# Delta rule: level 6's pair in 32-column tiles, a gate function and the last growth in another order

## The chip, the cores and the metric

One core of a Trainium2 chip runs the whole program. A core has TensorE (matmuls; in the profile PE, its weight loads PEld), VectorE (DVE), ScalarE (ACT), GpSimd (POOL) and the queues that issue DMAs (SP among them). Each engine works through its own list of instructions in order; engines wait for each other by semaphores. The metric is the device time of one execution in microseconds (us).

## The reference

Four layers follow each other, each with a layer norm and a residual: a gated linear scan, a mixture of experts, a gated delta rule, and an FFN with a Hadamard transform. The change lies in the third. With 4 batches of 512 tokens, 16 heads and 128 channels per head, it computes for each head, after projections, short convolutions and gates:

```python
def step(S, inp):
    qt, kt, vt, gt, bt = inp
    S = S * jnp.exp(gt)[..., :, None]
    u = (vt - jnp.einsum('bhk,bhkv->bhv', kt, S)) * bt[..., None]
    S = S + kt[..., None] * u[..., None, :]
    ot = jnp.einsum('bhk,bhkv->bhv', qt, S)
    return (S, ot)
```

over the tokens one after the other; then a norm and a gate on the output and the sum over heads through Wo.

## The kernel before, in words

`stage_delta` works by steps: one step is one head and one batch (64 steps, n = 4 x head + b, b = 0 to 3). The 512 tokens of a step lie in TB = 4 tiles of P = 128. Within a tile the recurrence becomes a triangular matrix that has to be inverted, and this is done by doubling: level j (0 to 6) joins blocks of 2^j tokens to blocks of twice that size. Each level has

- `pair(j)` on TensorE: products of keys (and queries) of the right halves with keys of the left halves, into the bank `pa` (L1281 for levels 0 to 4, L1285 for level 5, L1289 for level 6; for level 6, 64 left tokens by 64 right tokens for two results, keys and queries, side by side);
- `mask_a` and `mask_aq` on VectorE: what is kept of `pa`, for the keys (L1520, at level 6 the plain copy L1522) and the queries (L1529, at level 6 L1531);
- `level_y` on TensorE (L1303, L1306), `keep_y` on ScalarE (copy out of PSUM, L1748, at level 6 L1751), `level_zt` on TensorE (L1318, L1321), `growT` on VectorE (L1544, at level 6 L1548), and `turn_m` on VectorE (L1537, at level 5 L1539), which transposes the grown inverse for the next level;
- `scale(j)` on GpSimd (L1892 for keys and queries of the right halves, L1895 for the left ones): multiplies the decays in for the next level. It waits for `pair(j)` and `pair(j+1)` waits for it.

The order of the work is written out by hand, engine by engine, in the function of each engine. Between the levels stand the state's products of the step before (`state_r`, `state_u`, `state_s`) and the projections of the next step (`project`), so that TensorE has work while the others handle a level. Near the end of a step, behind level 5, the next step n+1 begins: TensorE runs `pair(6, n)`, `grams(n1)` (L1250, L1255), `level_zt(5)`, `pair(0, n1)`, `out_mm(1)` (L1376), `turn_v` (L1262), `level_y(6)`, `turn_kq` (L1329), `level_zt(6)`, and then the new step's `level_y(0)` (L1303). `pair(0, n1)` writes `pa` again, so it waits until all masks of step n are done. VectorE in the same stretch runs the taps of the third convolution (L1466), the two masks of level 6, `gram_sums` (L1484), `growT(5)`, `turn_m(5)`, `stats` (L1491 to L1503), `begin_mt` (L1508), the masks of level 0 (L1520, L1529), `collect(0)` (two L1585: they add the output of two token tiles to the accumulator and free a bank that `state_u(0)` of the next step writes), `growT(6)`, and `collect(1)`. `level_y(0)` of the new step waits for that L1520; its `level_zt(0)` waits for ScalarE's `keep_y(0)` and for `growT(6)`. With b = 2 ScalarE and VectorE also split the next head's weights into two halves (L1689 to L1691 and L1473), since the step with b = 3 already projects for the next head; with b = 0 GpSimd scales the head's output weights (L1924) ahead of `scale(0, n1)`.

ScalarE's gate for the next step is a chain: `gate_input` (L1713), then `gate_log` 0, 1 and 2 (absolute value, exponential, logarithm: L1719, L1722, L1725), then VectorE's `softplus` (L1479), then ScalarE's `decays` (L1729). It stands between the `keep_y` and `keep_u` (L1771) of levels 0 and 1.

Of the kernel before, what the change touches and what calls it, by code (L numbers as in the profile page):

```python
# [15 lines left out]
P = 128  # L16
# [910 lines left out]
Q = 32  # L927
# [33 lines left out]
def stage_delta(nc, x, ident, banks, a):  # L961
# [16 lines left out]
    with ctx:  # L978
# [232 lines left out]
        def _(pe):  # L1211
# [54 lines left out]
            def pair(j, n, p):  # L1266
# [7 lines left out]
                for i in range(TB):  # L1274
# [11 lines left out]
                    else:  # L1286
                        t = i * P
                        out = pa[0:HALF, :].rearrange("p (s i t) -> p s i t", s=2, i=TB)[:, :, i, :]
                        mm = mmul(out, kQ[:, p, t:t + HALF], kqP[:, p, :, t + HALF:t + P], start=True, stop=True)  # L1289
                mm.then_inc(pairs, 1)  # L1290
# [167 lines left out]
        def _(dve):  # L1458
# [52 lines left out]
            def mask_a(j, n):  # L1511
                dve.wait_ge(pairs, 7 * n + j + 1)
                if j == 0:
                    dve.wait_ge(aq_begun, n + 1)
                else:
                    dve.wait_ge(masked, 14 * n + 14 + 2 * j)
                if j < HL:
                    src = pa[:, 0:256].rearrange("p (s i t) -> p s i t", s=2, i=TB)
                    mk = dense(mask[:, j, :].unsqueeze(1).to_broadcast([P, TB, Q]), j)
                    v.tensor_tensor(right(AT[:, j, :, :], j), dense(src[:, 0], j), mk, ALU.mult).then_inc(masked, 1)  # L1520
                else:
                    v.tensor_copy(A6[0:HALF, :, :], pa[0:HALF, 0:256].rearrange("p (i t) -> p i t", i=TB)  # L1522
                                  ).then_inc(masked, 1)

            def mask_aq(j, n, p):
# [4 lines left out]
                else:  # L1530
                    v.tensor_copy(AqT[0:HALF, p, :, HALF:P], pa[0:HALF, 256:512].rearrange("p (i t) -> p i t", i=TB)  # L1531
                                  ).then_inc(masked, 1)

# [42 lines left out]

            def collect(half, n, b):

                if half == 0:
                    dve.wait_ge(ca_s, 2 * n + 2)  # L1580
                dve.wait_ge(wo_mm, 2 * n + half + 1)
                for i in (0, 1):
                    t = 2 * half + i
# [23 lines left out]
            with dve.Fori(0, H) as h:  # L1607
                for b in range(B):
# [55 lines left out]
                    mask_aq(0, n1, q)  # L1664
                    collect(0, n, b)
                    growT(6, n, p)
                    if b1 == B - 1:
                        dve.wait_ge(proj[4], n1 + 1)
# [15 lines left out]
        def _(act):  # L1684
# [120 lines left out]
            with act.Fori(0, H) as h:  # L1805
                for b in range(B):
# [8 lines left out]
                    gate_log(0, n1)  # L1815
                    gate_log(1, n1)

                    keep_y(1, n)
                    gate_log(2, n1)
                    keep_u(1, n)  # L1820
# [388 lines left out]
```

## Time and profile before

| what | value |
|---|---|
| runs shown | 2523.21, 2527.87, 2531.66 us; median 2527.87 |
| profiled execution | 2526.36 us, of which 2524.4 from the first to the last instruction (the span) |
| mean granted TensorE clock | 0.957 |
| busy in the span | TensorE 2249.6 us (89%), VectorE 1725.4 (68%), ScalarE 1353.0 (54%), GpSimd 1179.7 (47%) |
| L1289, level 6's pair | 512 instructions, median 273 ns each |
| L1285, level 5's pair | 2048 instructions, median 219 ns each |

Every row further below is of that one profiled execution. In a row of the order of time the first number is the start in us from the span's start, the second the time from the first start to the last end of the instructions that the row merges (their count is behind the x). Matmuls are pipelined, so a row's second number is longer than the time until the next row starts. What stands in brackets is how long the engine was idle before, and which instruction ended that.

### The profile page before, as it was taken

How to read it: one execution, taken by the hardware profiler on the slowest of the kernel's cores; microseconds unless marked ns; L12 is line 12 of the kernel's file. 1: busy time of each engine (PE TensorE's matmuls, PEld its weight loads, DVE VectorE, ACT ScalarE, POOL GpSimd, SP SyncE). 2: the span in 40 equal slices, each digit the busy share in tenths (PEclk: the TensorE clock that was granted, in tenths of full speed). 3: DMA queues.
4: the chain of work that ended last, by engine and by line, in shares of the span. 5: the costliest groups of instructions: out<-in, count | busy, mean ns of one | idle time of the engine just before them, and what ended most of it. 6: DMA issues, size and time to landing. Idle time of an engine off the chain costs nothing. (4 is left out here: it accounts for less than half of the span.)

```text
span 2524.4 us, 96698 instructions
## 1 busy us (share of the span) xinstructions
PE 2249.6 (89%) x38442; PEld 1699.4 (67%) x38442; DVE 1725.4 (68%) x4482; ACT 1353.0 (54%) x3011; POOL 1179.7 (47%) x1478
## 2 busy tenths in 40 slices
PE   3869896799999999999999999999999999995796
PEld 2445574577777777777777777777777777774464
DVE  5773364677777777777776777777777777776412
ACT  2243114566666666666665666666666666664312
POOL 0002002566665665656655666556656666652100
PEclk9989997899999999999999999999999999997898
DMA  1067810000000000000000000000000000000001
GB/s 62 1 188 215 230 46 17 15 12 5 11 5 11 5 11 5 13 11 5 11 5 11 5 11 5 13 11 5 11 5 11 5 11 5 13 3 25 28 1 33
DMA packets 23797, 68.91 MB, mean 27 GB/s; under 512 B 6849, under 2 KB 16290, under 8 KB 19490
## 3 DMA queue, kind: packets, MB, share of 16 engines
q1 hardware_dynamic: 22690, 60.89, 7.9%
q8 instruction: 320, 5.24, 0.9%
q0 software_dynamic: 768, 2.62, 0.4%
q14 instruction: 19, 0.16, 0.0%
HBM read 58.78 MB, written 4.72 MB: 25 GB/s over the span
## 5 line engine op out<-in xcount | busy, mean ns | idle before, releaser
L1892 POOL TENSOR_TENSOR da_kqP<-da_kqP,da_dec 128x512 f32<-128x512 f32 x449 | 541.9, 1207 | 551.0 <-PE bank L1281 459.8
L1466 DVE SCALAR_TENSOR_TENSOR da_y<-bank,da_hc,da_y 128x511 f32<-128x511 f32 (+2 forms) x585 | 433.6, 741 | 11.1 <-ACT da_y L1695 4.1
L1236 PE MATMUL bank<-da_xs,da_w 128*128 128x512 f16 x1170 | 322.3, 386 | 0.0
L1895 POOL TENSOR_TENSOR da_kQ<-da_kQ,da_dec 128x256 f32<-128x256 f32 x449 | 305.9, 681 | 0.0
L1318 PE MATMUL bank<-da_MTs,da_Yf 64*64 64x32 f32 x6144 | 254.6, 222 | 44.4 <-ACT da_Yf L1748 22.0
L1520 DVE TENSOR_TENSOR da_AT<-bank,da_mask 128x128 f32<-128x128 f32 x385 | 110.5, 287 | 256.9 <-PE bank L1281 231.3
L1318 PEld LDWEIGHTS bank<-da_MTs,da_Yf 64*64 64x64 f32 x6144 | 220.0, 136 | 74.2 <-issue 65.1
L1771 ACT ACTIVATE da_U<-bank 128x128 f32<-128x128 f32 x260 | 72.1, 277 | 328.8 <-PE bank L1345 328.8
L1748 ACT ACTIVATE da_Yf<-bank 128x128 f32<-128x128 f32 x384 | 107.4, 280 | 250.4 <-PE bank L1303 250.2
L1303 PEld LDWEIGHTS bank<-da_M,da_AT 64*64 64x64 f32 x5120 | 176.8, 136 | 75.6 <-issue 52.5
L1303 PE MATMUL bank<-da_M,da_AT 64*64 64x32 f32 x5120 | 212.5, 224 | 0.0
L1871 POOL TENSOR_TENSOR da_dec<-da_dec 128x256 f32<-128x256 f32 (+6 forms) x455 | 140.7, 309 | 125.5 <-DVE da_S L1563 94.9
L1281 PE MATMUL bank<-da_kqP,da_kQ 128*32 128x32 f32 x10272 | 151.9, 199 | 12.5 <-issue 6.9
L1880 POOL TENSOR_TENSOR da_kqP<-da_kq,da_dec 128x1024 f32<-128x1024 f32 x65 | 157.1, 2418 | 9.9 <-ACT da_kq L1701 9.9
L1236 PEld LDWEIGHTS bank<-da_xs,da_w 128*128 128x128 f16 x1170 | 117.3, 100 | 55.2 <-issue 4.8
L1376 PE MATMUL bank<-da_wo,da_og 128*128 128x256 f32 x520 | 149.3, 411 | 0.6 <-issue 0.6
L1544 DVE TENSOR_TENSOR da_MTs<-da_MTs,bank 128x128 f32<-128x128 f32 x384 | 108.2, 282 | 58.3 <-PE bank L1318 58.2
L1537 DVE STREAM_TRANSPOSE da_M<-da_MTs 128x256 f32<-128x256 f32 x320 | 141.1, 441 | 4.4
L1281 PEld LDWEIGHTS bank<-da_kqP,da_kQ 128*32 128x32 f32 x10272 | 114.7, 112 | 27.7 <-issue 14.5
L1695 ACT ACTIVATE da_y<-bank,da_hc 128x512 f32<-128x512 f32 x195 | 132.5, 680 | 1.6 <-PE bank L1236 1.6
L1529 DVE COPY_PREDICATED da_AqS<-da_mask,bank 128x128 f32<-128x128 uint32 x385 | 120.0, 312 | 0.0
L1236 PE MATMUL bank<-da_fgs,da_w 128*128 128x512 f16 x390 | 113.1, 402 | 6.6 <-DVE da_w L1473 5.9
(304 smaller groups left out, 4763.0 us busy)
## 6 DMA issues: line engine op xcount, KB each, us to landing
ex_wgu<-in_ex_wgu SPq DMA_DIRECT2D x16, 1408.0 KB
ex_wd<-in_ex_wd SPq DMA_DIRECT2D x16, 704.0 KB
da_w_raw<-in_da_w SPq DMA_DIRECT2D x17, 512.0 KB, 3.2
da_wo_raw<-in_da_wo SPq DMA_DIRECT2D x17, 128.0 KB, 2.0
x<-in_x SPq DMA_DIRECT2D x1, 2048.0 KB, 8.2
ex_tab<-ex_xh SPq DMA_DIRECT2D x1, 2048.0 KB, 11.0
ff_w_raw<-in_ff_w SPq DMA_DIRECT2D x1, 2048.0 KB, 9.5
out_x<-x SPq DMA_DIRECT2D x1, 2048.0 KB, 7.5
```

Of the source, the lines that this page charges most:

```text
L1236: mm = mmul(out, w[:, pw, r, :], src[:, px, c, b * L:(b + 1) * L], start=i == 0 and (s >= 3 or c == 0), stop=i == 2 and (s >= 3 or c == KC ...
L1281: mm = mmul(dense(out[:, :, own], j), kQ[:, p, t], right(kqP[:, p, :, t], j), start=True, stop=True)
L1303: mm = mmul(dense(pY[c:c + HALF, i * Q:(i + 1) * Q], j), AT[c:c + HALF, j, i, :], left(src[c:c + HALF, i, :], j), start=True, stop=True)
L1318: mm = mmul(dense(pZT[c:c + HALF, i * Q:(i + 1) * Q], j), Yf[c:c + HALF, j, i, :], right(MTs[c:c + HALF, p, i, :], j), start=True, stop=True)
L1376: mm = mmul((pO if half else pS)[:, i * D:(i + 1) * D], og[:, t * P:(t + 1) * P], wo[:, :], start=True, stop=True)
L1466: v.scalar_tensor_tensor(out=y[:, s, k:L], in0=pj[s][:, 0:L - k], scalar=hc[:, s * TAPS + 3 - k:s * TAPS + 4 - k], in1=y[:, s, k:L], op0=A ...
L1537: v.transpose(out=M[:, :, :], in_=MTs[:, p, :, :]).then_inc(m_kept, 1)
L1695: s_.activation(y[:, s, :], pj[s][:, :], ACT.Identity, scale=hc[:, s * TAPS + 3:s * TAPS + 4]).then_inc(tap0[s], 1)
L1871: g.tensor_tensor(dec[:, p, tot_at(j + 1):tot_at(j + 2)], src[:, :, 0], src[:, :, 1], ALU.mult).then_inc(tot, 1)
L1880: g.tensor_tensor(kqP[:, p, :, :], kq[:, p, :, :], dec[:, p, 0:L].unsqueeze(1).to_broadcast([P, 2, L]), ALU.mult).then_inc(kqP_begun, 1)
L1892: g.tensor_tensor(r, r, f[:, :, 0].unsqueeze(1).unsqueeze(3).to_broadcast([P, 2, nb, w_]), ALU.mult).then_inc(scaled, 1)
L1895: g.tensor_tensor(k, k, f[:, :, 1].unsqueeze(2).to_broadcast([P, nb, w_]), ALU.mult).then_inc(scaled, 1)
```

## The change

Level 6's pair: of each token tile the 64 left tokens were the columns of one matmul, always written to partitions 0 to 63. Now they are two matmuls of 32 columns, and odd token tiles go to partitions 64 to 127, so that four column tiles are used. The copies out of `pa` then come from two halves of the partitions: two copies for the keys and two for the queries, each of half the size. On VectorE `growT(6)` is put between the two halves of `collect(0)`; on ScalarE `keep_y(1)` is put ahead of `gate_log(1)`, which it stood behind.

```diff
--- before.py
+++ after.py
@@ -1284,9 +1284,12 @@
                                 t0 = i * P + c // 2 * HALF
                                 mm = mmul(out, kQ[:, p, t], kqP[:, p, :, t0 + Q:t0 + HALF], start=True, stop=True)
                     else:
-                        t = i * P
-                        out = pa[0:HALF, :].rearrange("p (s i t) -> p s i t", s=2, i=TB)[:, :, i, :]
-                        mm = mmul(out, kQ[:, p, t:t + HALF], kqP[:, p, :, t + HALF:t + P], start=True, stop=True)
+                        t0 = i * P
+                        for c in range(2):
+                            r0 = i % 2 * HALF + c * Q
+                            out = pa[r0:r0 + Q, 0:256].rearrange("p (s i t) -> p s i t", s=2, i=TB // 2)[:, :, i // 2, :]
+                            mm = mmul(out, kQ[:, p, t0 + c * Q:t0 + (c + 1) * Q], kqP[:, p, :, t0 + HALF:t0 + P],
+                                      start=True, stop=True)
                 mm.then_inc(pairs, 1)
 
             def level_y(j, n, p):
@@ -1519,8 +1522,10 @@
                     mk = dense(mask[:, j, :].unsqueeze(1).to_broadcast([P, TB, Q]), j)
                     v.tensor_tensor(right(AT[:, j, :, :], j), dense(src[:, 0], j), mk, ALU.mult).then_inc(masked, 1)
                 else:
-                    v.tensor_copy(A6[0:HALF, :, :], pa[0:HALF, 0:256].rearrange("p (i t) -> p i t", i=TB)
-                                  ).then_inc(masked, 1)
+                    for r in range(2):
+                        k = v.tensor_copy(A6[0:HALF, r:TB:2, :],
+                                          pa[r * HALF:(r + 1) * HALF, 0:P].rearrange("p (i t) -> p i t", i=TB // 2))
+                    k.then_inc(masked, 1)
 
             def mask_aq(j, n, p):
                 if j < HL:
@@ -1528,8 +1533,10 @@
                     mku = dense(mask[:, j, :].bitcast(U32).unsqueeze(1).to_broadcast([P, TB, Q]), j)
                     v.copy_predicated(right(AqS[:, p, :, :], j), mku, dense(src[:, 1], j)).then_inc(masked, 1)
                 else:
-                    v.tensor_copy(AqT[0:HALF, p, :, HALF:P], pa[0:HALF, 256:512].rearrange("p (i t) -> p i t", i=TB)
-                                  ).then_inc(masked, 1)
+                    for r in range(2):
+                        k = v.tensor_copy(AqT[0:HALF, p, r:TB:2, HALF:P],
+                                          pa[r * HALF:(r + 1) * HALF, P:2 * P].rearrange("p (i t) -> p i t", i=TB // 2))
+                    k.then_inc(masked, 1)
 
             def turn_m(j, n, p):
                 dve.wait_ge(grownT, 7 * n + 7 + j + 1)
@@ -1574,12 +1581,12 @@
                 v.scalar_tensor_tensor(out=ca[:, 0, :], in0=pO[:, 0:TB], scalar=1.0 / DK, in1=st[:, q, 1, :],
                                        op0=ALU.mult, op1=ALU.add).then_inc(ca_v, 1)
 
-            def collect(half, n, b):
+            def collect(half, n, b, parts=(0, 1)):
 
                 if half == 0:
                     dve.wait_ge(ca_s, 2 * n + 2)
                 dve.wait_ge(wo_mm, 2 * n + half + 1)
-                for i in (0, 1):
+                for i in parts:
                     t = 2 * half + i
                     row = (b - 1) % B * TB + t
                     v.scalar_tensor_tensor(out=acc[:, row, :], in0=(pO if half else pS)[:, i * D:(i + 1) * D],
@@ -1662,8 +1669,9 @@
 
                     mask_a(0, n1)
                     mask_aq(0, n1, q)
-                    collect(0, n, b)
+                    collect(0, n, b, (0,))
                     growT(6, n, p)
+                    collect(0, n, b, (1,))
                     if b1 == B - 1:
                         dve.wait_ge(proj[4], n1 + 1)
                         split_w(h + 1)
@@ -1813,9 +1821,9 @@
                         act.wait_ge(w_hi, 3 * h + 6)
                     gate_input(n1)
                     gate_log(0, n1)
+
+                    keep_y(1, n)
                     gate_log(1, n1)
-
-                    keep_y(1, n)
                     gate_log(2, n1)
                     keep_u(1, n)
                     first_tap(0, n1)
```

## Rows read from the trace of the kernel before

**Rows 1.** Windows: length, busy TensorE, weight loads, VectorE, ScalarE, GpSimd; clock; DMA share, GB/s.
```profile
463.19:2263.76 1800.57, 1722.04 (x34902) 1356.56 (x34903) 1364.24 (x3603) 1134.03 (x2566) 1108.83 (x1407) 0.98 0.03 8
1805.62:1833.60 27.98, 26.88 (x561) 21.25 (x560) 22.20 (x60) 18.07 (x43) 18.07 (x22) 1.00 0.07 21
777.34:806.81 29.47, 28.59 (x562) 22.09 (x560) 22.37 (x60) 18.17 (x43) 18.05 (x22) 0.94 0.08 21
```

**Rows 2.** TensorE, seam behind b = 1: start us, us, engine, line, op, tiles [idle before].
```profile
630.40 1.09 PE L1289 MATMUL bank<-da_kqP,da_kQ 128*64 128x128 f32 x8
631.42 0.66 PE L1250 MATMUL bank<-da_kq 128*32 128x64 f32 x32
...
632.90 0.46 PE L1281 MATMUL bank<-da_kqP,da_kQ 128*32 128x32 f32 x32
...
636.61 0.66 PE L1303 MATMUL bank<-da_MTs,da_AT 64*64 64x32 f32 x16
...
641.26 0.46 PE L1281 MATMUL bank<-da_kqP,da_kQ 128*32 128x32 f32 x32
642.01 0.60 PE L1318 MATMUL bank<-da_MTs,da_Yf 64*64 64x32 f32 x14 [0.30 <-ACT da_Yf L1748]
```

**Rows 3.** VectorE (DVE) in order of time, the same stretch.
```profile
631.61 0.41 DVE L1522 COPY da_A<-bank 64x256 f32<-64x256 f32 x1 [0.27 <-PE bank L1289]
631.95 0.41 DVE L1531 COPY da_AqT<-bank 64x256 f32<-64x256 f32 x1
...
633.33 0.30 DVE L1539 STREAM_TRANSPOSE da_M<-da_MTs 32x128 f32<-32x128 f32 x1
633.66 0.42 DVE L1491 TENSOR_TENSOR da_AqS<-bank,da_eye 128x256 f32<-128x256 f32 x1
...
634.45 0.56 DVE L1497 TENSOR_SCALAR da_st<-da_sums 128x4 f32<-128x4 f32 x1
...
635.37 0.43 DVE L1503 TENSOR_TENSOR da_st<-da_st,da_beta 128x4 f32<-128x4 f32 x1
...
636.18 0.28 DVE L1520 TENSOR_TENSOR da_AT<-bank,da_mask 128x128 f32<-128x128 f32 x1
```

**Rows 4.** GpSimd (POOL) in order of time, the same stretch.
```profile
633.48 1.50 POOL L1892 TENSOR_TENSOR da_kqP<-da_kqP,da_dec 128x512 f32<-128x512 f32 x1 [0.21 <-PE bank L1281]
634.94 0.84 POOL L1895 TENSOR_TENSOR da_kQ<-da_kQ,da_dec 128x256 f32<-128x256 f32 x1
```

**Rows 5.** TensorE in order of time, levels 4 and 5 of another step.
```profile
1508.01 0.46 PE L1281 MATMUL bank<-da_kqP,da_kQ 128*32 128x32 f32 x32
1508.55 0.66 PE L1318 MATMUL bank<-da_MTs,da_Yf 64*64 64x32 f32 x16
...
1512.13 0.65 PE L1285 MATMUL bank<-da_kqP,da_kQ 128*32 128x64 f32 x32
1512.71 0.98 PE L1318 MATMUL bank<-da_MTs,da_Yf 64*64 64x32 f32 x16
```

**Rows 6.** TensorE in order of time, seam behind a step with b = 0.
```profile
722.22 0.66 PE L1303 MATMUL bank<-da_MTs,da_AT 64*64 64x32 f32 x16 [1.33 <-DVE da_AT L1520]
```

**Rows 7.** TensorE in order of time, seam behind a step with b = 2.
```profile
1693.69 0.47 PE L1321 MATMUL bank<-da_MTs,da_Y 64*64 64x64 f32 x5 [0.33 <-ACT da_Y L1751]
...
1695.60 0.66 PE L1318 MATMUL bank<-da_MTs,da_Yf 64*64 64x32 f32 x16 [0.60 <-ACT da_Yf L1748]
```

**Rows 8.** Waits of TensorE: us in total, times, longest us.
```profile
PE bank L1318 <- ACT da_Yf L1748: 22.0, 65, 0.6
...
PE bank L1318 <- DVE da_MT L1548: 10.5, 42, 0.3
```

**Rows 9.** ScalarE (ACT) in order of time, level 1 of the step behind that seam.
```profile
641.07 0.63 ACT L1722 ACTIVATE da_gx<-da_gx 128x512 f32<-128x512 f32 x1
641.61 0.27 ACT L1748 ACTIVATE da_Yf<-bank 128x128 f32<-128x128 f32 x1
```

**Rows 10.** TensorE in order of time, a seam whose pair breaks off.
```profile
1519.47 0.45 PE L1281 MATMUL bank<-da_kqP,da_kQ 128*32 128x32 f32 x29 [0.57 <-issue]
```

## The prediction

> **What bounds the kernel now.** I read the table by windows first, then TensorE's order of time over one step, then the other engines beside it, then the waits. The delta stage is 1800.6 of the 2524.4 us, TensorE busy in 1722.0 of them at a granted clock of 0.98, the other engines at 1365 us or less [rows 1]. It runs 64 steps (16 heads times b = 0 to 3) of about 28.1 us. In the middle of a step TensorE's blocks stand end to end; it waits only round the seam between two steps. In the step with b = 1 at 629.8 us [rows 2] level 6's pair (L1289) takes 1.02 us from its start to the next block's, for 8 instructions. At the seam the new step's first product (L1303, 636.61) starts 0.15 us after VectorE's L1520 ends (636.46), so a signal takes 0.15 us. L1520 ends a chain on VectorE that runs without idle time from 633.33 on, and two links of it wait for GpSimd [rows 3, 4]: L1497, four elements, takes 0.56 us and ends at 635.01, just after GpSimd's L1892 (634.98); L1503 ends at 635.80, just after L1895 (635.78). GpSimd's L1892 in turn waited 0.21 us for level 0's pair (L1281, 632.90). So the seam hangs on: masks of level 6, then L1281, then GpSimd, then VectorE, then L1303.
>
> **Level 6's pair on TensorE.** 8 instructions of 64 columns in one column half become 16 of 32 columns, spread over four column tiles, each still streaming 128. Level 5's pair has that form with 64 streamed: 32 instructions in a block of 0.58 us [rows 5], (0.65 - 0.22) / 31 = 0.014 us apart. Twice the stream is 0.028 us, times 16 = 0.44 us; with the tail of that block, 0.58 - 0.45 = 0.13, it is 0.57, without it 0.44. The block falls from 1.02 to 0.44-0.57 us: 0.45 to 0.58 gained, 0.5 taken, if the next waits allow.
>
> **The masks on VectorE.** Two copies of 64x256 (0.41 us each, second starting 0.07 before the first ends) become four of 64x128. No row has that form; 128x128 from PSUM takes 0.28 (L1520) [rows 3], and I take 0.29; the other end is 0.41 as now. Whether they overlap decides more. L1491 has no wait of its own in the code, and yet starts at 633.66, 0.03 us after L1539 ends (633.63); L1539 is the one that writes from partition 32 on. The new copies alternate between PSUM partitions 0 and 64, so I take 0.03 after, as there, and not 0.07 before: a pitch of 0.32 us. The other bound is 0.22.
>
> The Trainium skill, page "VectorE: DVE Perf Modes", section "Two Vector instructions with no wait between them", has this as a model: an instruction whose start quadrant differs from that of the last read or write in the same memory is held until all earlier ones are done. By it the second, third and fourth copy and the op behind them are held; without it the forecast would be the first rival below.
>
> **The seam after the change**, in the times of that step. Today the first copy waits 0.27 us for TensorE, until 631.61; without that wait it starts as VectorE comes free, at 631.34, less the usual overlap of 0.07 at 631.27. Four copies end at 631.27 + 0.29 + 3 x 0.32 = 632.52 (today 632.36). The next pair, which rewrites that bank, can start at 632.52 + 0.15 = 632.67, where TensorE alone would be there at 632.40: it moves from 632.90 by 0.23, not by 0.5. GpSimd's L1892 moves with it to 633.25 (GpSimd is free at 633.27 today and a little earlier then), so L1497 ends at 634.78, L1503 at 635.57, L1520 at 636.23, L1303 starts at 636.38: 0.23 us gained. VectorE's own work reaches L1497 at about 634.3, early enough.
> - b = 1 and 3: 32 seams x 0.23 = 7.4 us.
> - b = 0: GpSimd has L1924 to do first, and TensorE stands 1.33 us at L1303 [rows 6]. GpSimd there follows TensorE, the chain moves by the same 0.23: 16 x 0.23 = 3.7 us. VectorE comes 0.1 us later against GpSimd than now, which in about two of these seams costs another turn of L1895 (0.8 us): minus 1.5.
> - b = 2: ScalarE is late (it splits the next head's weights); TensorE waits 0.33 us for its copy L1751 [rows 7], and nothing of the change shortens ScalarE's chain from level 5 on. Gain 0; TensorE's wait grows.
>
> **Last growth moved up** (L1548 in front of the second L1585). TensorE shows 42 waits for it, 10.5 us, and 65 for ScalarE's L1748 in front of the same line [rows 8]. Most of the 42 would only change their name, as L1748 is the next to be late. Bounds 0 and 42 x 0.25 = 10.5; I take 0.09 us in b = 0 alone, 1.4 us. The second L1585 ends some 0.4 us later; the product that needs its bank comes a block of 0.58 us behind L1318: covered. With b = 2 VectorE waits up to 0.4 us for the last product and the weight split slips by 0.1, which the two blocks ahead of the new weights' first use cover.
>
> **Gate function behind level 1's copy.** L1748 of level 1 now stands behind L1722 (641.07 to 641.70) and starts at 641.61 [rows 9]; L1318, which waits for it, starts 0.75 us after the pair L1281 [rows 2]. Where no gate function stands in front, that is 0.54 [rows 5]: 0.21 us to gain. TensorE shows 65 waits for this copy, 22.0 us [rows 8]; of the 16 that b = 2 can have at level 0, at 0.60 us [rows 7], I count 12, which stay: 22.0 - 7.2 = 14.8 us over 53, 0.28 each, less 0.08 (0.54 less the 0.46 that the pair's rows last) = 0.20, times 53 = 10.6 us. ScalarE then waits some 0.3 us in front of that copy, with the two gate functions queued behind; they end 0.45 us later; the softplus on VectorE that waits for them comes over 1 us after that: covered. Bounds 8 and 14.
>
> **Against it.** Instruction fetch: L1281 of the seam breaks off for 0.57 us with no releaser in one step [rows 10]; a denser pair in front leaves less time to fetch. At worst 0.23 in some 16 seams, 3.7; I take 2. Clock: a step with b = 3 whose seam in front had such a wait of ScalarE took 29.47 us at a granted clock of 0.94, another 27.98 at 1.00 [rows 1]: a short stretch at the lower level, 1.2 and not 2.4 GHz, costs 1.5 us. More waiting at b = 2 makes them likelier: I take three more, 4 us (bounds: three fewer, 16 more).
>
> **Sum:** 7.4 + 3.7 - 1.5 + 1.4 + 10.6 - 2 - 4 = 15.6 us. The profiled execution took 2526.4 us, so 2510.8; the median shown, 2527.9, is 1.5 above it and would give 2512. Forecast: 2511 us.
>
> **Rivals.**
> 1. *The copies overlap* (pitch 0.22). They end at 632.22, TensorE starts the pair at about 632.4, GpSimd's own work (633.15 to 633.27) binds where b is 1 or 3, nothing where it is 0: 32 x 0.3 + 16 x 0.5 = 17.6 us, with 12 and less 6 = 23.6: 2503 us. For it: L1522 and L1531 overlap now, both on partition 0. Against: L1491.
> 2. *The copies eat the gain.* At a pitch of 0.40 they end at 632.77 and the pair starts where it does now: only level 1's 10.6 us are left, less 4: 2520. At 0.44 (0.41 each) the seams lose 0.1: 2525.
> 3. *Clock.* After every b = 2 seam a slow stretch: 13 more than taken, 20 us: 2531. For it: the loop's mean clock, 0.98, says that such stretches stand in it already [rows 1]. Against: rows 1, where one of two steps behind b = 2 has none.
> 4. *Slower: the column tiles don't run side by side.* 16 instructions one behind the other, at 1.02 / 8 = 0.127 us, are 2.03 us; the copies start at 632.6, the pair at 634.0, 1.1 us late; 48 seams x 1.1 = 53, less 11: 2568. It decides from a block of 1.2 us up, where masks and pair come later than now. Against: rows 5, where 32 fit in 0.58 us. The Trainium skill, page "TensorE: Matmul & The Clock Gate", section "Packing small matmuls — row/col tiling", has weight loads overlapping matmuls in flight only on other row groups, and all of these use all rows; by that this rival would hold; the pace of 0.014 us in rows 5 doesn't bear it out.
> 5. *It doesn't do what it says*: ScalarE's early copy leaves the wait standing (its input later than I think): 2521.
>
> **How the numbers follow.** Forecast 0.50, rival 1 0.22, rival 2 0.13, rival 3 0.07, rival 4 0.04, rival 5 0.04. A measurement of this kernel tells about 0.3% from no change, 7.6 us: faster is below 2520.3. Of the forecast 0.94 lies there, all of rival 1, half of 2 and 5: 0.47 + 0.22 + 0.06 + 0.02 = 0.77. Slower takes rival 4 and a part of 3: 0.06. Same 0.17. Range: 2497 (rival 1 with the clock's 4 us and 2 more given back) to 2525 (rival 2's far end); above it rivals 3 and 4, below it some of rival 1.
>
> **What would show it.** Level 6's pair as 1024 instructions of 128*32, block 0.45 to 0.6 us. VectorE's four copies 0.32 apart, no wait for TensorE in front of them. The seam's L1281 some 0.23 us nearer to level 5's product and L1303 of the next step as much; level 1's L1281-to-L1318 0.54 instead of 0.75 us. Wrong if the seam moves by more than 0.35 or less than 0.1, if b = 2 steps get shorter by more than level 1's share, or if slow stretches become frequent.

## The result, and the profile after

Four runs of the changed kernel took 2547.11, 2550.79, 2551.28 and 2559.04 us, median 2551.03; the ratio to the kernel before is 1.0110, 95% interval 1.0065 to 1.0155. The change made the kernel slower by 1.1%, where 0.6% faster was forecast (2511, range 2497 to 2525). The profiled execution took 2559.04 us (before: 2526.36), its mean granted clock is 0.943 (before: 0.957); the other three runs have 0.946 to 0.949. All rows and sums below are of the profiled executions.

Windows of the changed kernel, columns as in [rows 1]: the whole delta loop, and 7.7 us behind a seam that follows a step with b = 0.

```profile
460.97:2296.83 1835.86, 1719.06 (x35405) 1352.38 (x35407) 1382.42 (x3728) 1139.97 (x2566) 1107.95 (x1407) 0.96 0.03 8
842.34:850.00 7.66, 7.66 (x124) 5.53 (x124) 3.51 (x11) 2.52 (x6) 1.99 (x2) 0.55 0.01 2
```

The loop is 35.3 us longer than in [rows 1], its clock 0.96 in place of 0.98. TensorE's busy time fell by 3.0 us only, and a part of that time ran at half speed: in the second window the clock is 0.55. The trace's clock record holds 14 stretches at the lower clock in the loop before (65 us together) and 26 after (130 us).

The seam itself came out nearly as forecast. TensorE in order of time, behind a step with b = 1 (answers [rows 2]; L1291 is the pair that was L1289, L1306 the product that was L1303, L1321 was L1318):

```profile
748.52 0.64 PE L1291 MATMUL bank<-da_kqP,da_kQ 128*32 128x128 f32 x16
748.98 0.63 PE L1250 MATMUL bank<-da_kq 128*32 128x64 f32 x32
...
750.72 0.46 PE L1281 MATMUL bank<-da_kqP,da_kQ 128*32 128x32 f32 x32 [0.21 <-DVE da_AqT L1537]
...
754.42 0.66 PE L1306 MATMUL bank<-da_MTs,da_AT 64*64 64x32 f32 x16
...
759.08 0.46 PE L1281 MATMUL bank<-da_kqP,da_kQ 128*32 128x32 f32 x32
759.62 0.66 PE L1321 MATMUL bank<-da_MTs,da_Yf 64*64 64x32 f32 x16
```

Level 6's block takes 748.98 - 748.52 = 0.46 us (1.02 before). The next pair starts 2.20 us behind it (2.50 before) and the new step's first product 5.90 us (6.21 before): both 0.3 us nearer. Level 1's pair and its next product are 0.54 us apart (0.75 before). VectorE (DVE) at the same seam (answers [rows 3]; each of the first two rows merges two copies):

```profile
749.37 0.58 DVE L1526 COPY da_A<-bank 64x128 f32<-64x128 f32 x2
749.98 0.59 DVE L1537 COPY da_AqT<-bank 64x128 f32<-64x128 f32 x2
750.60 0.42 DVE L1487 TENSOR_TENSOR da_gram<-bank,da_eye_all 128x256 f32<-128x256 f32 x1
```

Four copies in 750.60 - 749.37 = 1.23 us, 0.31 each: they don't overlap, as forecast (0.32).

What was not forecast stands elsewhere. The first place is the start of each head, here the step with b = 0 at 695.65 us; VectorE, then TensorE, in order of time:

```profile
696.25 1.25 DVE L1592 SCALAR_TENSOR_TENSOR da_acc<-bank,da_ca,da_acc 128x256 f32<-128x256 f32 x3
699.87 0.29 DVE L1523 TENSOR_TENSOR da_AT<-bank,da_mask 128x128 f32<-128x128 f32 x1 [2.37 <-issue]
...
700.39 0.45 DVE L1544 STREAM_TRANSPOSE da_M<-da_MTs 128x256 f32<-128x256 f32 x1
...
700.99 0.66 PE L1306 MATMUL bank<-da_M,da_AT 64*64 64x32 f32 x16 [1.25 <-DVE da_M L1544]
```

Between its last and its first operation of the loop, VectorE does nothing for 2.37 us and waits for nothing that the profile names ("issue"); in the kernel before these two operations follow each other at once. TensorE stands 1.25 us for it. The page's DMA part says what VectorE may wait for. Kernel before, then after (queue: packets, MB, share):

```profile
q14 instruction: 19, 0.16, 0.0%
```

```profile
q14 instruction: 95, 0.77, 0.1%
```

The 76 packets more are 8 KB each, five in each of 15 heads and one more. The trace counts 373 instructions of VectorE in a head before and 385 after (two copies and one repeated wait more in each of four steps). The first of the five starts as VectorE reaches the last instructions of the loop.

The second place is the seam behind a step with b = 0. GpSimd (POOL), VectorE and TensorE at the one that ends at 842.34 us:

```profile
838.85 0.61 POOL L1932 TENSOR_TENSOR da_wo<-da_wo_raw,da_onw 128x256 f32<-128x256 f32 x1 [1.05 <-PE bank L1379]
839.42 1.50 POOL L1900 TENSOR_TENSOR da_kqP<-da_kqP,da_dec 128x512 f32<-128x512 f32 x1
840.87 0.84 POOL L1903 TENSOR_TENSOR da_kQ<-da_kQ,da_dec 128x256 f32<-128x256 f32 x1
...
839.86 1.07 DVE L1506 TENSOR_TENSOR da_st<-da_st,da_beta 128x4 f32<-128x4 f32 x1 [0.17 <-DVE da_st L1504]
840.97 1.02 DVE L1511 TENSOR_TENSOR da_MTs<-da_eye,da_st 128x256 f32<-128x256 f32 x1
...
842.34 0.92 PE L1306 MATMUL bank<-da_MTs,da_AT 64*64 64x32 f32 x16 [1.33 <-DVE da_AT L1523]
```

L1506 takes 1.07 us for four elements and ends with GpSimd's L1900 (840.92); L1511 (0.42 us where GpSimd is idle, in the seam behind b = 1) takes 1.02 and ends 0.28 us behind L1903 (841.71); TensorE stands 1.33 us. Such seams, with 1.97 us or more from TensorE's L1324 to L1306, are 7 of 16 before and 11 of 16 after, and the stretch at clock 0.55 shown above stands right behind this one. Its blocks from L1306 to level 1's L1306 (842.34 to 848.96) take 6.6 us; the same blocks take 4.1 us behind the undisturbed seam (754.42 to 758.49).

The third place: TensorE's waits in the loop, in us in total, times, longest.

```profile
PE bank L1306 <- DVE da_M L1544: 17.9, 14, 1.4
PE bank L1321 <- ACT da_Yf L1756: 17.0, 47, 0.6
PE bank L1306 <- DVE da_AT L1523: 16.5, 13, 1.3
PE bank L1281 <- DVE da_AqT L1537: 16.0, 55, 0.5
PE bank L1281 <- issue: 10.4, 11, 1.6
PE bank L1321 <- issue: 5.5, 8, 1.9
```

17.9 us of VectorE's late start are new. All rows "issue" of TensorE in the loop together are 31 waits and 25.9 us here, 17 and 13.5 us before. One of them in each kernel, 3.7 and 3.9 us, stands at the jump of TensorE's own loop, which passes twice over 32 steps.

### The profile page after: what moved, and what is told of

Same layout as the page of the kernel before. It is cut to its first block and busy times, and to the rows that moved or that the text cites. A ratio compares the mean times of both kernels' runs of the same rounds, so it can differ in the third digit from the quotient of the medians.

```text
span 2556.7 us, 97913 instructions
## 1 busy us (share of the span) xinstructions
PE 2247.8 (88%) x38953; PEld 1695.4 (66%) x38954; DVE 1743.7 (68%) x4610; ACT 1357.9 (53%) x3011; POOL 1178.7 (46%) x1478
## 5 line engine op out<-in xcount | busy, mean ns | idle before, releaser
L1900 POOL TENSOR_TENSOR da_kqP<-da_kqP,da_dec 128x512 f32<-128x512 f32 x449 | 543.6, 1211 | 584.0 <-PE bank L1281 501.9
L1236 PE MATMUL bank<-da_xs,da_w 128*128 128x512 f16 x1170 | 329.6, 393 | 0.0
L1903 POOL TENSOR_TENSOR da_kQ<-da_kQ,da_dec 128x256 f32<-128x256 f32 x449 | 305.5, 680 | 0.0
L1523 DVE TENSOR_TENSOR da_AT<-bank,da_mask 128x128 f32<-128x128 f32 x385 | 110.9, 288 | 285.3 <-PE bank L1281 224.6
L1321 PE MATMUL bank<-da_MTs,da_Yf 64*64 64x32 f32 x6144 | 259.9, 223 | 39.2 <-ACT da_Yf L1756 17.5
L1321 PEld LDWEIGHTS bank<-da_MTs,da_Yf 64*64 64x64 f32 x6144 | 224.6, 137 | 69.7 <-issue 59.6
L1306 PEld LDWEIGHTS bank<-da_M,da_AT 64*64 64x64 f32 x5120 | 177.9, 136 | 95.9 <-issue 72.8
L1306 PE MATMUL bank<-da_M,da_AT 64*64 64x32 f32 x5120 | 213.1, 223 | 17.9 <-DVE da_M L1544 17.9
L1281 PE MATMUL bank<-da_kqP,da_kQ 128*32 128x32 f32 x10272 | 152.2, 200 | 31.5 <-DVE da_AqT L1537 16.2
L1281 PEld LDWEIGHTS bank<-da_kqP,da_kQ 128*32 128x32 f32 x10272 | 117.1, 113 | 49.1 <-issue 38.0
## 6 DMA issues: line engine op xcount, KB each, us to landing
ex_tab<-ex_xh SPq DMA_DIRECT2D x1, 2048.0 KB, 10.6
```

Source lines behind the costliest of these rows:

```text
L1236: mm = mmul(out, w[:, pw, r, :], src[:, px, c, b * L:(b + 1) * L], start=i == 0 and (s >= 3 or c == 0), stop=i == 2 and (s >= 3 or c == KC ...
L1281: mm = mmul(dense(out[:, :, own], j), kQ[:, p, t], right(kqP[:, p, :, t], j), start=True, stop=True)
L1306: mm = mmul(dense(pY[c:c + HALF, i * Q:(i + 1) * Q], j), AT[c:c + HALF, j, i, :], left(src[c:c + HALF, i, :], j), start=True, stop=True)
L1321: mm = mmul(dense(pZT[c:c + HALF, i * Q:(i + 1) * Q], j), Yf[c:c + HALF, j, i, :], right(MTs[c:c + HALF, p, i, :], j), start=True, stop=True)
L1900: g.tensor_tensor(r, r, f[:, :, 0].unsqueeze(1).unsqueeze(3).to_broadcast([P, 2, nb, w_]), ALU.mult).then_inc(scaled, 1)
L1903: g.tensor_tensor(k, k, f[:, :, 1].unsqueeze(2).to_broadcast([P, nb, w_]), ALU.mult).then_inc(scaled, 1)
```

## The experiments

Percentages are against runs of the kernel before on the same chip. The first theories: A, VectorE has to fetch its own code again in each head; B, it is late by the order of its work; C, only the clock.

**VectorE's loop longer, and nothing else (pad_in_loop).** In the kernel before, in each of the four steps of the loop:

```diff
                     tap(1, 3, n1)
+                    for _ in range(3):
+                        dve.sem_inc(spare, 1)
```

> The kernel before, with three semaphore increments more per step on VectorE, in the middle of the step where VectorE waits for TensorE anyway: 385 instructions per head instead of 373, no data work added or moved. Theory A (code fetch): the same 2.4 us of idle time at the jump as in the changed kernel, level 1's first product 1.3 us late in 15 steps, about 20 us: 2546 us. Theories B and C: 12 small instructions a head under cover, 2526 us, no fetches in the loop.

Measured: 2537.34 us, ratio 1.0061 (1.0037 to 1.0085). VectorE in order of time at the start of a head, and the page's queue 14:

```profile
693.87 0.86 DVE L1586 SCALAR_TENSOR_TENSOR da_acc<-bank,da_ca,da_acc 128x256 f32<-128x256 f32 x2
696.65 0.29 DVE L1521 TENSOR_TENSOR da_AT<-bank,da_mask 128x128 f32<-128x128 f32 x1 [1.92 <-issue]
```

```profile
q14 instruction: 94, 0.77, 0.1%
```

Idle time and packets are those of the changed kernel, without a copy or a moved operation: A; B and C have no place for it. The price is 0.6%, 15 us (20 expected).

**The same 12 instructions ahead of the loop (pad_ahead).** The loop stays at 373, and ends 12 instructions later:

```diff
+            for _ in range(12):
+                dve.sem_inc(spare, 1)
             dve.wait_ge(zeroed, ZEROED)
             with dve.Fori(0, H) as h:
```

> The kernel before, with 12 semaphore increments more on VectorE ahead of its loop; the loop keeps its 373 instructions but starts and ends 12 instructions later. Theory A in the form that blocks of 128 instructions count (the loop's end must not reach into a fourth block): the loop's end stands where the changed kernel's stands, so the same stall, 2546 us. Theory A in the form that only the loop's length counts: 2526 us and no fetches in the loop. Theories B and C: 2526 us.

Measured: 2541.46 us, ratio 1.0047 (1.0030 to 1.0065), again 94 packets. So it isn't the loop's length alone: where the loop stands in the code counts too.

**The changed kernel with four instructions less (short_waits).**

```diff
-                if half == 0:
+                if half == 0 and parts[0] == 0:
                     dve.wait_ge(ca_s, 2 * n + 2)
-                dve.wait_ge(wo_mm, 2 * n + half + 1)
+                if parts[0] == 0:
+                    dve.wait_ge(wo_mm, 2 * n + half + 1)
```

> The changed kernel, less the two semaphore waits that the second half of the split product repeats (they were passed just before on the same engine): VectorE's loop falls from 385 to 381 instructions per head, its data work is the same. Theory A (code fetch): VectorE's loop of 385 instructions has outgrown what stays resident between two passes, so each jump back to its start waits for a fetch (VectorE idle 2.4 us, level 1's first product 1.3 us late in the steps with b = 0, five 8 KB fetches per head). If the limit is 3 x 128 = 384 and the loop starts near a block's edge, 381 fits again: no idle time at the jump, queue 14 back to about 19 packets a row, about 20 us less than the changed kernel, 2531. If the limit is lower, still 2551. Theory B (the order of VectorE's work is what is late): nothing moves, 2551. Theory C (the clock alone): nothing at the jump moves, 2551.

Measured: 2537.98 us, ratio 1.0049 (1.0026 to 1.0072), and queue 14 is back:

```profile
q14 instruction: 19, 0.16, 0.0%
```

At 381 the loop stays resident, at 385 it doesn't, and TensorE's row of 17.9 us is gone. 1.0110 less 1.0049 is 0.6%, the 15 us of pad_in_loop; the two intervals overlap a little, so this run alone doesn't settle the size. But half of the loss is left, and all that the change should have gained.

**The gate function's part alone (gate_only).** The kernel before with `keep_y(1, n)` ahead of `gate_log(1, n1)`.

> The kernel before with one part of the change alone: level 1's copy ahead of the second gate function. My forecast for this part was 10.6 us: level 1's pair to its next product 0.54 instead of 0.75 us in most steps; 2516 us. If the clock or the fetch of TensorE's code gives it back: 2524 or more. VectorE's loop stays at 373 instructions, so theory A sees no stall at the jump.

Measured: 2515.38 us, ratio 0.9968 (0.9943 to 0.9994): 8 us faster. TensorE's wait for that copy fell from [rows 8]'s 22.0 us and 65 times to 7.4 us and 13 times. This part did what was forecast.

**Level 6's pair and masks alone (pair_only).** The changed kernel with the gate function and the last growth back in their old places; VectorE has 381 instructions a head.

> Of the change only level 6's pair in 32-column tiles with its four mask copies; the last growth and the gate function stand as before. VectorE's loop has 381 instructions per head, which fitted in the last run. My forecast for this part was 7.4 + 3.7 - 1.5 less 6 = 4 us: 2521. Theory A (the seam's 0.28 us is taken back by TensorE's own code fetch, by GpSimd's turns behind b = 0 and by more low-clock stretches): 2530 to 2545, with 20 or more stretches and the stall of 1.98 us in most seams behind b = 0.

Measured: 2548.06 us, ratio 1.0083 (1.0047 to 1.0119), above what was expected: this part alone costs 21 us, without VectorE's late start. The clock record has 24 stretches (130 us) in the loop, the seams of 1.97 us are 11 of 16. TensorE's waits with no releaser are 35 and 29.7 us, 11 of them and 13.1 us in front of L1281.

**GpSimd's third operation out of the seam (wo_late).** The kernel before; `scale(0, n1, q)` is the pair of L1892 and L1895:

```diff
                     scale(6, n, p)
+                    scale(0, n1, q)
                     if b == 0:
                         pool.wait_ge(wo_in, 16 * (h + 1))
...
                                         ALU.mult).then_inc(wo_scaled, 1)
-                    scale(0, n1, q)
```

> The kernel before, with GpSimd's scaling of the output weights (0.6 us, in the steps with b = 0 only) moved from in front of level 0's scalings of the next step to behind them. Theory A (the seam behind b = 0 hangs on GpSimd): there VectorE's small operations meet GpSimd's two scalings and wait for one or both of them; with the third operation out of the way GpSimd comes 0.7 us earlier and this seam looks like that of b = 1, second transposed block of level 6 to the next step's first product 0.6 us in place of 1.31 on average; 16 x 0.7 = 12 us. The low-clock stretches of the steps that follow (b = 1) come from this stall and go too, another 0.5 us each, 8 us: 2505 us. Theory B (those stretches come from elsewhere): 2513, with as many of them. Theory C (VectorE then meets other GpSimd work): 2525.

Measured: 2503.97 us, ratio 0.9911 (0.9880 to 0.9942). GpSimd, then TensorE, at a seam behind b = 0:

```profile
837.01 1.50 POOL L1892 TENSOR_TENSOR da_kqP<-da_kqP,da_dec 128x512 f32<-128x512 f32 x1 [0.92 <-PE bank L1281]
838.47 0.84 POOL L1895 TENSOR_TENSOR da_kQ<-da_kQ,da_dec 128x256 f32<-128x256 f32 x1
839.27 0.61 POOL L1925 TENSOR_TENSOR da_wo<-da_wo_raw,da_onw 128x256 f32<-128x256 f32 x1
...
840.51 0.66 PE L1303 MATMUL bank<-da_MTs,da_AT 64*64 64x32 f32 x16 [0.30 <-DVE da_AT L1520]
```

TensorE waits 0.30 us in place of 1.33 [rows 6]. Of the 7 slow stretches right behind these seams 2 are left. So the stall, and with it those stretches, come from the three GpSimd operations that VectorE's small ones meet.

**All of the change with both mended (after_wo_late).** short_waits with the edit of wo_late.

> All of the change, with VectorE's two repeated waits left out (381 instructions in its loop) and GpSimd's scaling of the output weights moved behind level 0's scalings. Theory A: as in the expectation for the kernel before with that move, but with more to gain, since the stall of 1.98 us stands in 11 of 16 such seams here: 16 x 0.9 = 14 us and 0.6 us each in the step behind, 10 us: 2514 us, from 2538. If the clock stretches come from the denser pair at the seam: 2524 with 20 or more of them.

Measured: 2515.41 us, ratio 0.9965 (0.9940 to 0.9989), as theory A has it. But it leaves 19 stretches (82 us), and 35 waits of TensorE with no releaser, 31.8 us, the most so far; the largest two rows:

```profile
PE bank L1281 <- issue: 13.8, 12, 2.1
...
PE bank L1321 <- issue: 7.5, 10, 2.1
```

**The same without the pair and the growth (gate_wo_late).** The kernel before with the edits of gate_only and wo_late.

> The kernel before with level 1's copy ahead of the second gate function and GpSimd's scaling of the output weights moved, and neither level 6's pair nor the last growth touched. Theory A: the gains add, 2515 - 20 = 2495 us. If the change to level 6's pair pays once the stalls behind it are gone, the run with all of the change is faster than this one by up to 10 us; if the denser pair only brings fetch waits and clock, this one is faster by 10 to 20.

Measured: 2493.11 us, ratio 0.9863 (0.9821 to 0.9906). The two gains add, and all of the change is 22 us slower than this: the pair or the growth costs where it should gain. The next run parts them.

**With the growth added (gate_growth_wo).** gate_wo_late with `growT(6)` between the halves of `collect(0)`, the repeated waits left out.

> The kernel before with the gate function behind level 1's copy, the last growth moved up (with the repeated waits left out, so VectorE's loop stays at 373) and GpSimd's scaling of the output weights moved; level 6's pair as before. Against the same without the growth (2493 us, where TensorE waits 47 times, 11.9 us, for that growth in front of level 0's transposed block): my forecast for the growth was 1.4 us, since those waits only change their name to ScalarE's copy: 2492. If they really go: 2482.

Measured: 2484.01 us, ratio 0.9851 (0.9821 to 0.9882); the intervals overlap, so the times don't settle the size. The waits do. Of gate_wo_late and of this kernel:

```profile
PE bank L1318 <- DVE da_MT L1548: 11.6, 46, 0.3
PE bank L1318 <- ACT da_Yf L1748: 7.6, 14, 0.6
```

```profile
PE bank L1318 <- ACT da_Yf L1750: 17.8, 59, 0.6
```

19.2 us become 17.8: the waits changed their name and 1.4 us went, as forecast. So the growth doesn't cost. What after_wo_late (0.9965) has beyond this kernel (0.9851) is level 6's pair with its masks: the pair in 32-column tiles costs 1.1%.

**What makes the pair cost?** A new theory A: the 0.28 us that TensorE now stands at each seam for the four copies bring the lower clock. Rival B: TensorE's code, which denser instructions outrun. Two kernels were to tell them apart. In the first (filler), after_wo_late gets ahead of `mm.then_inc(stat_mm, 1)`:

```diff
+                for k in range(20):
+                    i, c = k // 4 % TB, k % 4
+                    t = slice(i * P + c * Q, i * P + (c + 1) * Q)
+                    at = 2 * TB * Q + i * Q
+                    mm = mmul(pG[c * Q:(c + 1) * Q, at:at + Q], kq[:, p, 1, t], kq[:, p, 1, t],
+                              start=True, stop=True)
```

> All of the change with the two repeated waits out and the output weights' scaling moved (2515 us, 19 stretches at the lower clock in the loop), plus 20 of the grams' 32-column products issued a second time (same values to the same places, ahead of their signal): 0.27 us of TensorE work more in the place where TensorE now stands 0.28 us for the mask copies, so level 0's pair should start where it did. Theory A (the new wait of 0.28 us at the seam is what brings the lower clock): stretches fall from 19 to 12 or fewer, 2500 to 2506 us. Theory B (the denser instructions, or the waits of TensorE for its own code): as many stretches, and 2515 to 2520, since 40 more instructions a step are to be fetched.

Measured: 2602.66 us, ratio 1.0335 (1.0297 to 1.0373), far outside both. A falls: the wait for the copies is gone from the trace, and there are 26 stretches. TensorE's waits:

```profile
PE bank L1287 <- issue: 50.0, 36, 1.9
PE bank L1327 <- issue: 29.1, 18, 2.2
...
PE bank L1261 <- issue: 20.7, 10, 2.4
```

These three and the small ones are 66 waits, 103.0 us, up by 71 us from after_wo_late's 31.8. The 20 products are 40 matmuls and 40 weight loads in the trace (twice what the expectation said), so a step has 80 instructions more, in 0.33 us.

Where such waits stand tells what they are. Four rows of the kernel before, two of TensorE's first pass through its loop and two of the second:

```profile
605.25 0.45 PE L1281 MATMUL bank<-da_kqP,da_kQ 128*32 128x32 f32 x29 [0.82 <-issue]
689.76 0.27 PE L1281 MATMUL bank<-da_kqP,da_kQ 128*32 128x32 f32 x7 [1.00 <-issue]
...
1519.47 0.45 PE L1281 MATMUL bank<-da_kqP,da_kQ 128*32 128x32 f32 x29 [0.57 <-issue]
1603.81 0.27 PE L1281 MATMUL bank<-da_kqP,da_kQ 128*32 128x32 f32 x7 [0.66 <-issue]
```

The pair breaks off in front of its last 29 and its last 7 matmuls in both passes. Count TensorE's records (matmuls, weight loads, its own waits and register operations): the jump aside, these waits stand whole multiples of 256 records apart within a pass, to within 1. All 17 end 2.2 to 2.8 us after a 16 KB packet starts on queue 8, TensorE's instruction queue, and such moments make up a tenth of the loop. So they are waits for code, at the edges of its pieces; most stand where an edge falls into the dense stretch behind level 6's pair. A step of the filler is 1275 to 1280 records, almost exactly five pieces, so an edge falls there in each step: 63 of its 66 waits. With 1179 to 1184 records a step (old pair) or 1195 to 1200 (32 columns) the edge moves on from step to step. The 71 us are thus owed to where the filler puts the edges as well as to its denser code.

In the second (two_copies) the masks of level 6 are again one copy each, which leave out the odd token tiles:

```diff
-                    for r in range(2):
-                        k = v.tensor_copy(A6[0:HALF, r:TB:2, :],
-                                          pa[r * HALF:(r + 1) * HALF, 0:P].rearrange("p (i t) -> p i t", i=TB // 2))
-                    k.then_inc(masked, 1)
+                    v.tensor_copy(A6[0:HALF, :, :].rearrange("p (i r) t -> p i r t", r=2),
+                                  pa[0:HALF, 0:P].rearrange("p (i t) -> p i t", i=TB // 2).unsqueeze(2)
+                                  .to_broadcast([HALF, TB // 2, 2, HALF])).then_inc(masked, 1)
```

> The same kernel as the filler's without the filler, but with two mask copies of 64x256 for level 6 in place of four of 64x128: they read the even token tiles' part of the bank twice, so the odd token tiles' masks are left out (wrong values in them). TensorE's pair stays in 32-column tiles, its wait for the copies (0.28 us in every step) goes, VectorE's loop is back at 373 instructions. Theory A (that wait brings the lower clock): level 0's pair starts 0.28 us earlier and the stretches fall from 19 to 12 or fewer: 2515 - 48 x 0.28 (13) - 10 = 2490 to 2496 us. Theory B (TensorE's fetch of its code, which then has 0.28 us less time): the stalls at level 0's pair grow by as much in the steps they strike, as many stretches as before, 2505 to 2512.

Measured: 2535.18 us, ratio 1.0055 (1.0029 to 1.0082): slower than with four copies, outside both. GpSimd, VectorE and TensorE at the seam behind a step with b = 1:

```profile
744.66 1.50 POOL L1899 TENSOR_TENSOR da_kqP<-da_kqP,da_dec 128x512 f32<-128x512 f32 x1
746.13 0.83 POOL L1902 TENSOR_TENSOR da_kQ<-da_kQ,da_dec 128x256 f32<-128x256 f32 x1
...
745.43 1.56 DVE L1500 TENSOR_SCALAR da_st<-da_sums 128x4 f32<-128x4 f32 x1
...
748.33 0.66 PE L1306 MATMUL bank<-da_MTs,da_AT 64*64 64x32 f32 x16 [0.67 <-DVE da_AT L1523]
```

Level 0's pair did start earlier, and GpSimd with it; now L1500 meets both GpSimd operations and ends with the second (746.99 and 746.96): 1.56 us for four elements. TensorE waits 0.67 us where it did not wait. An earlier pair is not an earlier seam. This run doesn't tell A from B.

**Fewer, wider instructions (wide_tiles).** after_wo_late, with level 6's pair as 8 matmuls of 64 columns, odd token tiles on the upper partitions:

```diff
-                        for c in range(2):
-                            r0 = i % 2 * HALF + c * Q
-                            out = pa[r0:r0 + Q, 0:256].rearrange("p (s i t) -> p s i t", s=2, i=TB // 2)[:, :, i // 2, :]
-                            mm = mmul(out, kQ[:, p, t0 + c * Q:t0 + (c + 1) * Q], kqP[:, p, :, t0 + HALF:t0 + P],
-                                      start=True, stop=True)
+                        r0 = i % 2 * HALF
+                        out = pa[r0:r0 + HALF, 0:256].rearrange("p (s i t) -> p s i t", s=2, i=TB // 2)[:, :, i // 2, :]
+                        mm = mmul(out, kQ[:, p, t0:t0 + HALF], kqP[:, p, :, t0 + HALF:t0 + P], start=True, stop=True)
```

> All of the change with the two repeated waits out and the output weights' scaling moved (2515 us), but level 6's pair as 8 instructions of 64 columns again, odd token tiles on the upper partitions, two side by side in the two column halves, with the same four mask copies. Theory A (the cost of the change to the pair is TensorE's code fetch, which more and shorter instructions outrun): the block takes 0.5 to 0.6 us in place of 0.46, TensorE has 16 entries a step fewer to fetch, and its waits with no releaser in the loop, 35 times and 31.8 us in the run with 32-column tiles, fall towards the 15 to 17 times and 10 to 14 us of the kernels with the old pair: 2490 to 2505 us. Theory B (the wait for four copies, or the shorter block itself, brings the loss): as many such waits as before and 2512 to 2520. If the two halves do not run side by side, the block is 1.02 us and the time that of the old pair with four copies, about 2490 to 2500.

Measured: 2479.27 us, ratio 0.9829 (0.9799 to 0.9860), the fastest of all and under what A expected. TensorE in order of time at a seam behind b = 1, and its waits:

```profile
742.54 0.66 PE L1290 MATMUL bank<-da_kqP,da_kQ 128*64 128x128 f32 x8
743.12 0.65 PE L1250 MATMUL bank<-da_kq 128*32 128x64 f32 x32
...
744.74 0.46 PE L1281 MATMUL bank<-da_kqP,da_kQ 128*32 128x32 f32 x32
...
748.44 0.66 PE L1304 MATMUL bank<-da_MTs,da_AT 64*64 64x32 f32 x16
```

```profile
PE bank L1281 <- issue: 11.1, 11, 1.1
```

The block is 0.58 us: two column halves do run side by side. The next pair starts 2.20 us behind it and L1304 5.90 us, the same as with 32-column tiles (2.20 and 5.90 above), since the copies end when they did. Yet the kernel is 1.4%, 34 us, faster than after_wo_late. What fell: the waits with no releaser, from 35 (31.8 us) to 18 (17.7 us), and the stretches, from 19 (82 us) to 11 (44 us). In the code only level 6's pair differs, in its width and by 8 matmuls and 8 weight loads a step; in the trace TensorE's wait for the four copies goes too (55 waits, 11.6 us in after_wo_late), as the longer block covers it. The stretches tell the two apart: of the 19 in after_wo_late 11 start within 2 us of the end of a wait for code and none behind the wait for the copies alone; in wide_tiles 1 of 11 does, in the filler 25 of 26. So the pair's loss goes through TensorE's code and not through the wait at the seam.

wide_tiles has as many records a step as the kernels with the old pair, and the edges at the same records. Of the edges that fall 184 to 269 records behind the start of level 6's pair, TensorE waits at 11 of 20 in gate_growth_wo (0.5 us on average), at 14 of 20 in wide_tiles (0.9 us) and at 20 of 22 in after_wo_late (1.1 us). With the shorter block the waits get longer at the same edges; the 32-column form has more and longer ones. Its edges stand at other instructions, though, and no run moves them alone: how much of its loss comes from the number of instructions and how much from these places is not shown.

Against gate_growth_wo, with the old pair (0.9851), the intervals overlap: what the wide pair itself gains, some 5 us by the medians, is not told from nothing.

## Why the prediction was wrong, point by point

The mechanisms of the seam held; the terms against it were mis-sized, and one place was missing.

- **Level 6's block**: forecast 0.44 to 0.57 us, 0.46 measured. The rival of serial column tiles is out: 0.46 us in place of 2.03. The trace does not bear out the sentence on weight loads that the prediction cites from the Trainium skill (page "TensorE: Matmul & The Clock Gate", section "Packing small matmuls — row/col tiling"), and that sentence was a weak ground for the rival, as a table of the same section has three column tiles 2.38 times as fast as one behind the other.
- **Copies**: forecast 0.32 apart, 0.31 measured; the two rivals built on their pace (overlap, and 0.40 or more) are out.
- **The seam behind b = 1**: forecast 0.23, 0.30 measured in the step shown. Behind b = 2 the wait for ScalarE's copy stayed at 3.1 us (10 times, before and after), as the masks came later there (waits of up to 0.5 us in front of L1281); in pair_only, without that, it grew to 6.2 us, as said.
- **Gate function**: forecast 10.6 us; 8 us alone (1.5 to 14), and level 1's distance 0.54 as forecast. **Last growth**: forecast 1.4 us; 1.4 us of waits. The rival by which the change doesn't do what it says is out.
- **Instruction fetch, "I take 2", at worst 3.7**: mis-sized. TensorE's waits for code grew by 25.9 - 13.5 = 12.4 us. I had taken the 0.23 us that the seam gets shorter, and not that TensorE waits at more edges and longer (behind the pair at 12 of 20 and 0.6 us before, at 16 of 22 and 1.0 us after); such waits now also stand at L1321, where none did before (L1318).
- **VectorE's code** was in no term: I counted the time of the copies, and not that a head has 12 instructions more. It costs 15 us (pad_in_loop, short_waits), with 17.9 us of waits in the trace.
- **b = 0, "in about two of these seams another turn"**: four more of the 16 (7 to 11), so the 3.7 us of gain there became a loss: from L1324 to L1306 1.50 us on average after, 1.31 before, 3 us.
- **Clock, "three more, 4 us", bounds up to 16 more**: 12 more, 65 us more at the lower clock. TensorE's idle time in the loop grew by 34 us: 17.9 for VectorE's late start, 16.0 for the four copies, 12.4 for code and 4.4 in front of L1306 (L1523) more, 14.9 in front of L1321 (L1318 before) and 1.9 elsewhere less. Its busy time fell by 3.0 us only, where the pair's shorter blocks alone save 63 x 0.56 = 35. So some 32 us came back through the clock, half of 65; this is an estimate. The rival "Clock" had 13 stretches beyond the three taken, all behind b = 2, for 20 us. Of the 26 that came 4 stand behind b = 2 (2 before), 11 behind b = 0 (7 before), 3 behind VectorE's late start, and most others behind waits for code. The prediction's own sign of being wrong, frequent slow stretches, came true.

In the fourteen profiles the loop's time at the lower clock goes roughly with TensorE's idle time in it: 38 us with 40 us idle (gate_growth_wo), 65 with 67 (before), 82 with 78 (after_wo_late), 130 with 101 (after), 116 with 132 (filler); gate_only falls out of line, 85 with 55. That a stall brings the stretch behind it is shown for the seam behind b = 0, where wo_late took away the stall and 5 of 7 stretches. For waits for code it rests on where the stretches start, and on wide_tiles, where both went; for the others it is argued.

## What to carry to other kernels

Count instructions as well as microseconds, on every engine that the change touches: a loop that just stayed resident can lose more at its jump than the edit gains, and the page's row for instruction queues shows it before any wait does. Where small matmuls stand close, see where waits with no releaser fall, and try the form with fewer and wider ones: here it was 1.4% faster, though its block is a little longer. And where small VectorE operations meet long GpSimd ones, look at the order of GpSimd's list first: one operation moved there was worth 0.9%.

## What the runs showed of the hardware

- VectorE's code comes in pieces of 8 KB on queue 14. In the changed kernel's loop three of the five in a head start within some ten instructions of its jump, the others some 130 and 260 behind it; at 381 instructions, or at 373 in the old place, none is fetched after the first pass, and at 373 placed 12 further on they are. A jump back to code that is gone costs 1.8 to 2.6 us of VectorE. The Trainium skill, page "Runtime: NRT & Kernel Launch", section "Instruction fetch mechanics", says that a taken branch to a target outside the window at hand forces a fetch before execution goes on. The trace agrees, with 2.37 us.
- TensorE's code comes in pieces of 16 KB (queue 8), 256 of its records each, and it can wait at their edges, at the same instructions in each pass. The same section of that page of the Trainium skill has the cost of crossing such a boundary as mostly hidden, and fetching as hidden behind the pace at which instructions are issued. Here the trace differs: waits of up to 2.4 us at an edge (2.8 to 3.9 at the jump of its loop), 13.5 us in the loop before, and 103.0 us in the filler, where an edge meets the densest stretch in each step.
- A VectorE operation on four elements of SBUF took 1.07 and 1.56 us beside GpSimd operations, and ended with them.
